# Expert tiles of a decoder layer: first product with the weights stationary, tiles in a fixed order

**Profiler page.** How to read it: one execution, slowest core, us unless ns; L and a number is a source line. 1 busy time by engine, 2 the same in 40 slices (tenths; PEclk the granted TensorE clock), 3 DMA queues, 4 the chain that set the end, 5 groups by cost and what they waited for, 6 DMA issues and landing times. The chain is left out here.

```text
span 208.3 us, 4285 instructions
## 1 busy us (share of the span) xinstructions
PE 171.4 (82%) x1168; PEld 133.8 (64%) x1169; DVE 132.9 (64%) x365; ACT 112.7 (54%) x284; POOL 76.1 (37%) x125
## 2 busy tenths in 40 slices
PE   6799799974998889999731867999999999999700
PEld 6689678652886679878521834776667766777400
DVE  0216956789877866787878815357866678666730
ACT  2366555693778677768650016555665546655200
POOL 4381243447044112211310430234445544464440
PEclk9999999999699999999985589999999999999965
DMA  4999996798025866771600010001100111001100
GB/s 137 314 296 362 298 226 158 245 355 323 25 74 176 256 189 254 268 271 49 204 27 0 4 46 25 28 0 55 33 25 25 37 50 32 28 19 35 50 5 14
DMA packets 17005, 26.13 MB, mean 125 GB/s; under 512 B 1738, under 2 KB 13284, under 8 KB 16992
## 3 DMA queue, kind: packets, MB, share of 16 engines
q1 hardware_dynamic: 14848, 22.74, 35.1%
q0 software_dynamic: 1472, 2.71, 4.7%
q10 hardware_dynamic: 672, 0.52, 0.8%
HBM read 24.12 MB, written 2.37 MB: 127 GB/s over the span
## 5 line engine op out<-in xcount | busy, mean ns | idle before, releaser
L438 ACT ACTIVATE work<-bank 128x224 f32<-128x224 f32 (+3 forms) x66 | 30.1, 457 | 35.6 <-PE bank L904 14.3
L647 DVE TENSOR_TENSOR w_all<-w_all 128x1024 bf16<-128x1024 f32 x32 | 38.1, 1218 | 0.0
L574 ACT ACTIVATE work<-bank,b1T 128x128 f32<-128x128 f32 x88 | 26.4, 373 | 17.9 <-PE bank L1128 17.9
L438 ACT ACTIVATE w_all<-w_all 128x1024 f16<-128x1024 f32 x32 | 33.2, 1051 | 0.0
L323 POOL TENSOR_TENSOR st<-st 112x1 f32<-112x1 f32 (+1 forms) x27 | 10.8, 401 | 53.5 <-DVE st L627 53.5
L839 DVE CAST work<-work 128x256 f16<-128x256 f32 x44 | 13.5, 307 | 19.2 <-ACT work L574 19.2
L389 POOL DMA_INDIRECT work<-x_rows,idx_in x13 | 15.1, 1160 | 26.1 <-DVE idx_in L818 10.3
L1139 PE MATMUL bank<-w_all,work 128*128 x88 | 24.0, 273 | 0.3 <-DVE work L841 0.2
L1140 PE MATMUL bank<-w_all,work 128*128 x88 | 24.0, 273 | 0.0
L1141 PE MATMUL bank<-w_all,work 128*128 x88 | 24.0, 273 | 0.0
L892 PE MATMUL bank<-work 128*112 128x112 f32 (+2 forms) x72 | 16.4, 352 | 5.4 <-DVE work L799 3.5
(11 more groups left out here) (168 smaller groups left out, 335.8 us busy)
## 6 DMA issues: line engine op xcount, KB each, us to landing
w_all<-in_L_ffn_w SPq DMA_DIRECT2D x32, 512.0 KB, 9.7
work<-in_ctx SPq DMA_DIRECT2D x8, 375.0 KB
x_rows<-x SPq DMA_DIRECT2D x8, 112.0 KB, 2.5
work<-in_x SPq DMA_DIRECT2D x1, 448.0 KB, 10.2
work<-in_x SPq DMA_DIRECT2D x1, 336.0 KB, 5.9
wqk_s<-in_L_attn_W_qk ACTq DMA_DIRECT2D x1, 256.0 KB, 3.9
w_all<-in_L_xattn_Wq SPq DMA_DIRECT2D x1, 256.0 KB, 6.0
w_all<-in_L_attn_W_v ACTq DMA_DIRECT2D x1, 256.0 KB, 6.8
```

The lines of the kernel that those rows point to most:

```text
L438: return act.activation(dst, src, ACT.Copy, scale=scale)
L574: last = act.activation(hid[:, c * P:(c + 1) * P], bank[2 + h][:, k * P:(k + 1) * P], ACT.Relu, bias=b1T[:, bass.ds(e * FC + c, 1)])
L647: dve.tensor_tensor(low(i // 4, i % 4, 0, QW), raw(i, 0, QW), high(i // 4, i % 4, 0, QW), ALU.subtract).then_inc(s["lo_ready"], 1)
```

**Old kernel.**

| | before |
|---|---|
| median of 3 runs (all) | 214.64 us (210.52, 214.76, 214.64) |
| profiled execution, its span | 210.05 us, 208.3 us |
| busy TensorE / VectorE / ScalarE / GpSimd | 171.4 / 132.9 / 112.7 / 76.1 us |
| 175 to 190 us: TensorE / VectorE / ScalarE busy | 15.00 / 10.83 / 8.62 us |
| mean granted TensorE clock; from 145 to 190 us | 0.939; 1.00 |
| first product of tile 0 starts; of tile 1; of tile 10 | 122.45; 127.71; 186.72 us |
| last matmul starts; last scatter starts | 196.4; 202.40 us |

**Task.**

```python
# per batch b of 8, S = 112, D = 256; context 375 rows
def _L0_ffn_ref(x, gate_w, gate_b, expert_bias, w1, b1, w2, b2):   # D_FF = 1024, 8 experts
    gate_logits = jnp.einsum('bsd,ed->bse', x, gate_w) + gate_b + expert_bias
    top_idx = jnp.argmax(gate_logits, axis=-1)
    out = jnp.zeros_like(x)
    for e in range(NUM_EXPERTS):
        mask = (top_idx == e)[..., None].astype(x.dtype)
        h = jax.nn.relu(jnp.einsum('bsd,df->bsf', x, w1[e]) + b1[e])
        y = jnp.einsum('bsf,fd->bsd', h, w2[e]) + b2[e]
        out = out + mask * y
    return out
x = _layernorm(x + _L0_attn_ref(x, L0_attn_W_qk, L0_attn_W_v, L0_attn_alibi_slope), axis=-1)
x = _layernorm(x + _L0_xattn_ref(ctx_1024, ctx_1024, x, L0_xattn_Wk, L0_xattn_Wv, ...), axis=-1)
x = _layernorm(x + _L0_ffn_ref(x, L0_ffn_gate_w, L0_ffn_gate_b, ...), axis=-1)
return x
```

**Patch.** The first product now has 128x128 pieces of w1 stationary and the 128 rows of the tile moving, and its result comes out transposed, so ScalarE applies bias and ReLU straight from its banks; the copy and the eight transposes are gone. The tiles have a fixed order: tile i below 8 belongs to expert i, and tiles 8 to 10 are spill tiles for experts with over 128 rows (further tiles, up to 14, are conditional). The w1 of each spill tile is copied by DMA inside SBUF (2 x 1024 f32 columns on 128 partitions each) to a place fixed at compile time. The instructions of tiles 0 to 10 are written out, with constants for addresses, except w2 and biases of spill tiles. Rows are gathered into a ring of 6 tiles, ahead of use, without the copy that kept them for the residual; the tables of rows are indexed directly. The products of a tile wait for the splits of their own expert alone, and two of the last splits move behind tiles 0 and 1. The routing arithmetic on VectorE changes to number the tiles so, with a few more small operations of 8 columns (left out below).

```diff
-    SLOTS = TILES + E - 1
-    COLS = SLOTS + 4
+    SPILL = TILES - 1
+    COLS = E + SPILL
+    ALWAYS = E + 3
+    RING = 6
...
+        def first_weights(i, at, n, part):
+            if i < E:
+                return part(i, 0, at, n), part(i, 1, at, n)
+            k = i - E
+            e, q = (E, 0) if k == 0 else (E, 2) if k == 1 else (0, 0)
+            return part(e, q, at, n), part(e, q + 1, at, n)
...
+            sp.wait_ge(s["used_ready"], 2)
+            sp.wait_ge(s["lo_ready"], QUARTERS)
+            for k in range(ALWAYS - E):
+                e = sp.value_load(spill_expert[0:1, k:k + 1], min_val=0, max_val=E - 1)
+                if k == 2:
+                    sp.wait_ge(s["h1_psum"], 1)
+                    for copied in spill_in[:2]:
+                        sp.wait_ge(copied, 16)
+                to = (0 if k == 2 else 4 * E + 2 * k) * QW
+                sp.dma_start(w_all[:, to:to + 2 * QW], w_all[:, bass.ds(e * 4 * QW, 2 * QW)]).then_inc(spill_in[k], 16)
...
-            def gather(u, k):
-                pool.wait_ge(idx_ready[u], k + 1)
-                waited(pool)
-                pool.indirect_dma_start(xg[u], None, x2_rows, bass.IndirectOffsetOnAxis(ap=idx_in[u][:, :].bitcast(U32), axis=0),
-                                        bounds_check=last_row, oob_is_err=False).then_inc(gathered[u], 16)
-            def rows_in(t, u):
-                n = 2 * t + u
-                pool.wait_ge(gathered[u], 16 * (t + 1))
-                pool.wait_ge(s["y3_ready"], n + 1)
-                waited(pool)
-                pool.tensor_scalar(x_keep[u], xg[u], 1.0, 0.0, ALU.mult, ALU.add).then_inc(s["kept"], 1)
-                pool.wait_ge(s["kept"], n + 1)
-                pool.wait_ge(s["xgT_psum"], n + 1)
-                gather(u, t + 1)
-            def rows_out(t, u):
-                pool.wait_ge(s["o_ready"], 2 * t + u + 1)
-                pool.wait_ge(oidx_ready[u], t + 1)
+            def gather(i):
+                pool.indirect_dma_start(xg[i % RING], None, x2_rows, bass.IndirectOffsetOnAxis(ap=row_in[:, i:i + 1].bitcast(U32), axis=0),
+                                        bounds_check=last_row, oob_is_err=False).then_inc(gathered[i % RING], 16)
+            def scatter(i):
+                pool.wait_ge(s["o_ready"], i + 1)
                 waited(pool)
                 pool.indirect_dma_start(out.rearrange("b s d -> (b s) d"),
-                                        bass.IndirectOffsetOnAxis(ap=idx_out[u][:, :].bitcast(U32), axis=0),
-                                        y3n[u], None, bounds_check=last_row, oob_is_err=False).then_inc(scattered[u], 16)
+                                        bass.IndirectOffsetOnAxis(ap=row_out[:, i:i + 1].bitcast(U32), axis=0),
+                                        y3n[i % 2], None, bounds_check=last_row, oob_is_err=False).then_inc(scattered[i % 2], 16)
 
             for u in range(2):
                 pool.wait_ge(s[f"x2_stored{u}"], 16 * B // 2)
-            gather(0, 0)
-            gather(1, 0)
+            pool.wait_ge(s["rows_in_ready"], 1)
+            for i in range(RING):
+                gather(i)
             pool.wait_ge(s["used_ready"], 2)
-            used = pool.value_load(slots_used[0:1, 0:1], min_val=TILES, max_val=SLOTS)
+            used = pool.value_load(tiles_used[0:1, 0:1], min_val=E, max_val=COLS)
+            pool.wait_ge(s["rows_out_ready"], 1)
+            for i in range(ALWAYS):
+                rstd(3, i, P)
+                if i + RING < ALWAYS:
+                    pool.wait_ge(s["y3_ready"], i + 1)
+                    gather(i + RING)
+                scatter(i)
             for u in range(2):
-                rows_in(0, u)
-            with pool.Fori(1, SLOTS // 2 + 1) as t:
-                for u in range(2):
-                    n = 2 * t + u
-                    with pool.If(n < used + 2):
-                        rstd(3, n - 2, P)
-                    with pool.If(n < used):
-                        rows_in(t, u)
-                    with pool.If(n < used + 2):
-                        rows_out(t - 1, u)
-            for u in range(2):
-                slots = (used + 1 - u) // 2
-                pool.wait_ge(scattered[u], 16 * slots)
-                pool.wait_ge(gathered[u], 16 * (slots + 1))
+                pool.wait_ge(scattered[u], 16 * ((ALWAYS + 1 - u) // 2))
+            with ExitStack() as deeper:
+                for i in range(ALWAYS, COLS):
+                    deeper.enter_context(pool.If(i < used))
+                    pool.wait_ge(s["y3_ready"], i - RING + 1)
+                    gather(i)
+                    rstd(3, i, P)
+                    scatter(i)
+                    pool.wait_ge(scattered[i % 2], 16 * (i // 2 + 1))
...
-            def rows_hi(n, u):
-                act.wait_ge(s["xgT_psum"], n + 1)
-                copy(xgT_hi[u], cols2(6, P)).then_inc(s["xgT_hi_ready"], 1)
-            rows_hi(0, 0)
+            def rows_hi(i):
+                act.wait_ge(s["xgT_psum"], i + 1)
+                copy(xgT_hi[i % 2], cols2(6, P)).then_inc(s["xgT_hi_ready"], 1)
+            def relu_half(i, e, h):
+                act.wait_ge(s[f"h{h}_psum"], i + 1)
+                for k in range(FC // 2):
+                    c = h * FC // 2 + k
+                    if k % 2 == 0 and i:
+                        act.wait_ge(s[f"lo{c // 2}_ready"], i)
+                    bias = b1T[:, e * FC + c:e * FC + c + 1] if isinstance(e, int) else b1T[:, bass.ds(e * FC + c, 1)]
+                    last = act.activation(hid[:, c * P:(c + 1) * P], bank[h][:, k * P:(k + 1) * P], ACT.Relu, bias=bias)
+                    if k % 2 == 1:
+                        last.then_inc(s[f"h{c // 2}_ready"], 1)
             act.wait_ge(s["gwT_ready"], 1)
             act.wait_ge(s["used_ready"], 2)
-            used = act.value_load(slots_used[0:1, 0:1], min_val=TILES, max_val=SLOTS)
-            with act.Fori(0, SLOTS // 2) as t:
-                for u in range(2):
-                    n = 2 * t + u
-                    with act.If(n < used):
-                        e = act.value_load(slot_expert[0:1, bass.ds(n, 1)], min_val=0, max_val=E - 1)
-                        for h in range(2):
-                            act.wait_ge(s[f"pre{h}_psum"], n + 1)
-                            copy(pre[:, h * FH:(h + 1) * FH], bank[h][:, :]).then_inc(s[f"pre{h}_ready"], 1)
-                        for h in range(2):
-                            act.wait_ge(s[f"hT{h}_psum"], n + 1)
-                            for k in range(FC // 2):
-                                c = h * FC // 2 + k
-                                last = act.activation(hid[:, c * P:(c + 1) * P], bank[2 + h][:, k * P:(k + 1) * P], ACT.Relu,
-                                                      bias=b1T[:, bass.ds(e * FC + c, 1)])
-                                if k % 2 == 1:
-                                    last.then_inc(s[f"h{c // 2}_ready"], 1)
-                                if c == 1:
-                                    rows_hi(n + 1, 1 - u)
+            used = act.value_load(tiles_used[0:1, 0:1], min_val=E, max_val=COLS)
+            spill = [act.value_load(spill_expert[0:1, k:k + 1], min_val=0, max_val=E - 1) for k in range(ALWAYS - E)]
+            rows_hi(0)
+            for i in range(ALWAYS):
+                e = i if i < E else spill[i - E]
+                relu_half(i, e, 0)
+                if i + 1 < ALWAYS:
+                    rows_hi(i + 1)
+                relu_half(i, e, 1)
+            with ExitStack() as deeper:
+                for i in range(ALWAYS, COLS):
+                    deeper.enter_context(act.If(i < used))
+                    e = act.value_load(spill_expert[0:1, i - E:i - E + 1], min_val=0, max_val=E - 1)
+                    rows_hi(i)
+                    for h in range(2):
+                        relu_half(i, e, h)
...
-            split_lo(QUARTERS)
-            dve.sem_inc(s["y3_ready"], 2)
-            def rows_lo(n, u):
-                dve.wait_ge(s["xgT_hi_ready"], n + 1)
-                dve.tensor_tensor(xgT_lo[u], cols2(6, P), xgT_hi[u], ALU.subtract).then_inc(s["xgT_lo_ready"], 1)
-            def split_hidden(n, u, q):
+            dve.tensor_tensor(row_out[:, :], bank[7][:, 0:COLS], unused, ALU.add).then_inc(s["rows_out_ready"], 1)
+            split_lo(2)
+            def rows_lo(i):
+                dve.wait_ge(s["xgT_hi_ready"], i + 1)
+                dve.tensor_tensor(xgT_lo[i % 2], cols2(6, P), xgT_hi[i % 2], ALU.subtract).then_inc(s["xgT_lo_ready"], 1)
+            def split_hidden(i, q):
                 at = slice(q * QF, (q + 1) * QF)
-                dve.wait_ge(s[f"h{q}_ready"], n + 1)
-                dve.tensor_copy(hid_hi[u][:, at], hid[:, at]).then_inc(s[f"hi{q}_ready"], 1)
-                dve.wait_ge(s[f"hi{q}_ready"], n + 1)
-                dve.tensor_tensor(hid_lo[u][:, at], hid[:, at], hid_hi[u][:, at], ALU.subtract).then_inc(s[f"lo{q}_ready"], 1)
-            def first_half(n, u):
```

(271 more changed lines are left out.)

14 lines of the change are left out of this document (6 added, 8 removed).

**Effect.** The kernel now needs 7.1% less time.

The changed kernel takes 198.0 us (median; 195.12 to 200.37) against 213.02 us before, over four runs of each: a ratio of 0.9289, 95% interval 0.9097 to 0.9481. Each ratio here compares the faster executions of both kernels alone, so it is not quite the quotient of the medians. The changed kernel's profiled execution, 199.2 us, has a span of 197.4 us.

What follows compares the result with a forecast made beforehand. TensorE sets the pace; nine steady tiles (9 us), start (1.5), last tile (about 2) and finish (6 to nearer 3), less 0.2 for routing, save about 16 us from 214.64. Predicted 197.5 us, range 191.5 to 203.

Steps and rivals of the forecast that it cites:

- a tile 5.55 instead of 6.55 us: Steady tile on TensorE: without transposes (0.87 us) and most of the register-address gap, it falls from 6.55 to about 5.55 us.
- Weight loads hide: First product: each weight load hides under the matmul before it, so 48 matmuls of 128 columns again take 2.6 us.
- loads that do not hide: Strongest opposing case: 128x128 loads cost 98 ns each, 48 pairs over 5 us, tile 8 us, near 225 us; slower 0.03.
- the saving of a short gap: Steady tile on TensorE: most of the gap at the register addresses goes, part of the fall to about 5.55 us.
- the finish: From last matmul to last scatter: 6 us becomes nearer 3, as there are no loop steps or register branches.
- nine steady tiles: Steady tiles on TensorE: nine of them together save 9 us.
- tile 0 to tile 1: Start: tile 1 no longer waits for tile 0's copy, transposes and ReLU; 5.26 us becomes about 3.7, saving 1.5 us.
- the last tile: End: the last tile loses the copy and transposes ahead of its second product, saving about 2 us.
- routing longer: Routing arithmetic: its greater length costs 0.2 us.
- The on-chip copies: Copies of w1, 1 MB each: they have 30 us before tile 8 and stay off the path.

**Why the prediction was right, with two steps missed.**

The time forecast was 197.5 us, and 198.0 us was measured, 15.0 us under the kernel before (ratio 0.9289, interval 0.9097 to 0.9481).

- **The main cause: TensorE has 0.9 us less to do in each tile, and TensorE is what each tile waits for.** The forecast gave a tile 5.55 instead of 6.55 us; it takes 5.63. Adding eight idle transposes to TensorE alone lengthened every tile by 0.87 us and the kernel to 206.7 us. Putting the old first product back (rows stationary, with copy and transposes) while the fixed order, the constants and the early gathers stayed gave tiles of 6.41 to 6.55 us and 211.6 us, a ratio of 0.9882 to the kernel before. Compared stretch by stretch from the first product of tile 0 on, and with a late gather (1.65 us) and a first product for the most part at a granted clock of 0.50 (1.69 us) of that execution taken off, the product's form makes 11.5 of the 13.3 us that the two traces differ by. The new order and the written-out program on their own make the other 1.8 us, about 0.1 us a tile of it.
- **Weight loads hide.** The forecast took 48 matmuls of 128 columns to cost what 12 of 512 do, 2.6 us, from eight matmuls with fresh weights 33 ns apart, at a granted clock of 0.50 there. They cost 2.68 us, 56 ns each, with loads of 98 ns in between. The Trainium skill, on the page TensorE: Matmul & The Clock Gate (section Back-to-back issue gap), gives N/2.4 + 2.5 ns for an isolated matmul, which is 55.8 ns at 128 columns and 215.8 ns at 512. By that rule the trace agrees, with 56 and 216 ns, although these matmuls stand in a stream with loads. The same section states sustained spacings of 81 and 131 ns for such a stream; this trace has neither. An estimate from that page's 81 ns would give 3.9 us for the product and 6.8 us for a tile, longer than before. The forecast's own figures for loads that do not hide (over 5 us for the 48, 8 us a tile) follow from no sum: 48 loads of 98 ns one after another are 4.7 us, and with the columns behind each 7.3 us.
- **Missed: how the form could have failed, and what the constants are for.** The forecast named unhidden loads as the one way to a slower kernel and counted constant addresses as the saving of a short gap, 0.13 us a tile. With the same matmuls addressed through registers the kernel took 216.7 us (ratio 1.017, interval 1.0111 to 1.023). Two register instructions per three matmuls stretch each such group from 0.17 to 0.25 us and the product from 2.68 to 4.06 us. With registers loaded right ahead of each tile it takes 7.4 us; where they were loaded long before, 6.65 us, still more than the 6.55 of the kernel before. So without constants the steady tile gains nothing. With 512 columns a matmul, the same register instructions cost nothing inside the product (0.216 us apart either way).
- **Missed: the finish, in size and in cause.** From the last matmul to the last scatter the forecast said 6 us becomes nearer 3, since loop and branches go; it went from 5.99 to 4.35 us. Loop and branches were 0.2 us of that at most: with them gone but the old first product in place it still took 5.80 us, with either order on VectorE. There VectorE takes up the residual of the last tile but one behind the last tile's splits, 0.9 us before the last matmul; in the changed kernel it does so 2.35 us before. The last tile's residual, statistics, root, normalisation and a 0.77 us issue of the scatter still follow one another. Moving the scatter of the last tile but one behind the last root left it at 4.38 us, in one execution.
- **Held, somewhat smaller:** nine steady tiles 8.3 us (forecast 9), tile 0 to tile 1 1.2 us (1.5), the last tile 1.7 us (2), routing longer by 0.2 us (5.75 to 5.94 us from the logits to the table). The tiles, the finish and 0.5 us behind the last scatter are 13.3 us in the two traces, and tile 0 began 0.5 us sooner after the logits. The forecast's terms add up to 15.3 us, which it called about 16. That the forecast time came within 0.5 us is partly luck: single executions spread from 195 to 200 us.
- **The on-chip copies** take 5.2 us each and never hold TensorE in the changed kernel: the tiles that use them follow at the same 5.63 us. They are not free, though. They keep the DMA engines 91 to 99% busy, and a gather issued among them takes 6.8 us, where one at the same place in a kernel without the copies takes 3.3. With rows gathered six tiles ahead nobody waits for it; with the old product and four tiles ahead TensorE waited 1.65 us.

**What to carry to other kernels.**

When a product's result has to be transposed for the next step, swap what is stationary: with 128 rows in a tile the columns that move stay the same in number (48 x 128 for 12 x 512), and copy and transposes go. Do it only if the short matmuls get constant addresses; count the register instructions between them, which 256 and 512 columns hide and 128 do not. Where a register has to be used, load it long before. If part of the operands is found at run time, copying them early to a fixed place (here 1 MB in 5.2 us, off the path) buys those constants; let no transfer that is needed soon fall among the copies. When two forms are compared, look at the finish too: here it shortened by the form, and not by the loop that went.

**What the runs showed of the hardware.**

- TensorE started 128x128 weight loads and 128-column matmuls every 56 ns over 48 in a row, 2 ns above a quarter of the 216 ns of a 512-column matmul.
- Register instructions in TensorE's stream, two for each three matmuls, lengthened a group of three 128-column matmuls from 0.17 to 0.25 us, and no group of 256 columns (24 matmuls in 2.62 us) or 512 (0.216 us apart).
- In the kernel with register addresses the first four or five groups of tiles 8, 9 and 10, whose registers were loaded long before, still ran at 56 ns a matmul (tile 9 from 186.13 to 186.92) before they slowed down; that their instructions had been prepared during the product before is likely and was not tested.
- A register loaded right ahead of its use left TensorE a gap of 0.2 to 0.35 us a tile in one form and 0.5 us in the other.
- A gather issued while the on-chip copies kept the DMA engines 91 to 99% busy took 6.8 us from issue to landing, in the changed kernel and in the one with the old product; without the copies the gather at that place took 3.3 us.
- At a granted clock of 0.50 for the most part, a first product of twelve 512-column matmuls took 4.29 us, at 1.00 2.60 us.
- A scatter began 0.77 us after the tile that it stores was ready, both times in the changed kernel's last chain.
- An order on VectorE that suits one form of the product cost the other 0.75 us of waiting in every steady tile, and 5 us in all (216.9 against 211.6 us).
